# Projection and self-attention in one block, with the first two heads' scores between the last k and v tiles

**Trace summary.** How to read it: one execution, slowest core, us unless ns; L and a number is a source line. 1 busy time by engine, 2 the same in 40 slices (tenths; PEclk the granted TensorE clock), 3 DMA queues, 4 the chain that set the end, 5 groups by cost and what they waited for, 6 DMA issues and landing times. The chain is left out here.

```text
span 2255.6 us, 39284 instructions
## 1 busy us (share of the span) xinstructions
PE 2198.7 (97%) x12424; PEld 1887.3 (84%) x12424; DVE 1654.7 (73%) x2955; ACT 1094.6 (49%) x2426; POOL 972.6 (43%) x1098
## 2 busy tenths in 40 slices
PE   8999999999999899989999999989999999989997
PEld 7888788888888788988888888878888888879997
DVE  4865499999999644447777777777777777876664
ACT  4211199999999300354444443444444443344342
POOL 4464278888888766212222222212222222232221
PEclk9999989999999999999999999999999999999998
DMA  5444245444444263732122212263122221132111
GB/s 189 150 138 128 94 123 148 119 110 110 109 110 104 96 235 139 261 131 75 57 74 74 74 58 73 75 224 112 57 73 74 74 74 56 61 118 74 74 65 47
DMA packets 132795, 239.06 MB, mean 106 GB/s; under 512 B 49408, under 2 KB 58624, under 8 KB 132736
## 3 DMA queue, kind: packets, MB, share of 16 engines
q1 hardware_dynamic: 126400, 215.22, 30.6%
q10 hardware_dynamic: 6336, 23.07, 2.5%
HBM read 164.82 MB, written 52.43 MB: 96 GB/s over the span
## 5 line engine op out<-in xcount | busy, mean ns | idle before, releaser
L674 POOL TENSOR_TENSOR probs<-probs,share 128x128 f32<-128x128 f32 (+3 forms) x512 | 355.6, 725 | 69.3 <-DVE share L632 69.3
L1391 DVE TENSOR_TENSOR acc<-o_ps,acc 128x512 f32<-128x512 f32 x504 | 334.6, 686 | 67.0 <-PE o_ps L1225 59.5
L1467 POOL TENSOR_TENSOR xp<-xp,xshare 128x512 f32<-128x512 f32 x64 | 66.9, 1046 | 686.4 <-DVE xshare L1380 686.4
L1299 ACT CAST uh<-gu_ps 64x512 fp32r<-64x512 f32 x256 | 148.7, 581 | 296.7 <-PE gu_ps L1185 293.6
L570 ACT ACTIVATE probs<-sc,low 128x128 f32<-128x128 f32 (+3 forms) x512 | 285.6, 605 | 0.0
L1366 DVE TENSOR_TENSOR ul<-gu_ps,uh 64x512 fp32r<-64x512 f32 x256 | 176.2, 688 | 73.0 <-ACT uh L1299 71.2
L636 DVE TENSOR_TENSOR pTl<-tp,pTh 128x512 fp32r<-128x512 f32 (+1 forms) x256 | 208.7, 816 | 7.9 <-ACT pTh L575 2.6
L1195 PE MATMUL s_ps<-x1Th,gh 128*128 128x512 f32 x512 | 206.3, 403 | 2.3 <-DVE x1Tl L1397 2.3
L1225 PE MATMUL o_ps<-uh,xpTh 128*128 128x512 f32 x504 | 206.1, 409 | 2.2 <-DVE acc L1391 2.2
L1195 PE MATMUL s_ps<-x1Tl,gh 128*128 128x512 f32 x512 | 203.2, 397 | 0.0
L1195 PE MATMUL s_ps<-x1Th,gl 128*128 128x512 f32 x512 | 202.4, 395 | 0.0
(11 more groups left out here) (230 smaller groups left out, 5492.4 us busy)
## 6 DMA issues: line engine op xcount, KB each, us to landing
wq_raw<-in_wqT_dram SPq DMA_DIRECT2D x32, 1024.0 KB, 4.9
xwo_raw<-in_xa_wo_dram SPq DMA_DIRECT2D x32, 1024.0 KB, 4.9
qT<-qs SPq DMA_DIRECT2D x384, 64.0 KB, 1.8
x_raw<-in_xT_dram SPq DMA_DIRECT2D x32, 256.0 KB, 3.1
qs<-qk_hi SPq DMA_DIRECT2D x32, 256.0 KB, 2.0
qs<-qk_lo SPq DMA_DIRECT2D x32, 256.0 KB, 2.0
rest<-both SPq DMA_DIRECT2D x64, 128.0 KB, 2.2
attended<-both SPq DMA_DIRECT2D x64, 128.0 KB, 2.3
```

The source lines that it names most:

```text
L674: nc.gpsimd.tensor_tensor(s, s, share[:, j, q:q + 1].to_broadcast([P, PW[q]]), ALU.mult).then_inc(shared, 1)
L1391: nc.vector.tensor_tensor(a, sum_bank(n, t, j), a, ALU.add).then_inc(added[j], 1)
```

**Starting point.**

| | before |
|---|---|
| median of 3 runs | 2257.2 us |
| the profiled execution's own time | 2257.31 us |
| its span | 2255.6 us |
| TensorE busy | 2198.7 us (97%) |
| VectorE busy | 1654.7 us (73%) |
| ScalarE busy | 1094.6 us (49%) |
| GpSimd busy | 972.6 us (43%) |
| mean granted TensorE clock | 0.992 |
| TensorE waits in the first 420 us | 7.9 us, 4.3 us and 0.9 us |

**Task.**

```python
q = rope((x @ Wq).reshape(b, s, 32, 32).transpose(0, 2, 1, 3))
k = rope((x @ Wk).reshape(b, s, 8, 32).transpose(0, 2, 1, 3))
v = (x @ Wv).reshape(b, s, 8, 32).transpose(0, 2, 1, 3)
qg = q.reshape(b, 8, 4, s, 32)
scores = jnp.einsum('bkgqd,bkmd->bkgqm', qg, k) / np.sqrt(32)
attn = softmax(where(causal, scores, -inf))
out = jnp.einsum('bkgqm,bkmd->bkgqd', attn, v)
x = layernorm(x + merge_heads(out) @ Wo)
...                       # cross-attention and feed-forward part
```

**Patch.** The two stages become one block: `project_qkv` returns its five engine programs and they run ahead of those of `attend`. Heads 0 and 1 of the first group are scored after the last k tile and after the first v tile of the last batch; their minima and exponentials are placed between the work of the last tiles. Head 2 is scored after the last v tile, and head 3 between the two parts of head 0's transposes. The last k tile of each batch is rounded right after its own copy, not after the next tile's. At the start, 20 matmuls on constants run ahead of the first product, and the tables are spread and transposed after the first half of the first slice. GpSimd's memsets wait for the last stores of q and k.

```diff
@@ project_qkv
+        sb("totals_place", [P, 3 * GQ * TPB + 2 * P])
-        block = ctx.enter_context(nc.Block())
+        state.update(qkv_made=made, qkv_summed=summed, qkv_copied=copied, qkv_stored=stored, qkv_rest=rest)
...
-            pe.wait_ge(made, 6)
-            pe.wait_ge(cs_spread, 2)
-            for n in range(2):
-                for t in range(TPB):
-                    last = nc.tensor.transpose(ps[:, 6 + n, t * P:(t + 1) * P], raw[:, n, t * P:(t + 1) * P], ident[:])
-                last.then_inc(table_turned, 1)
+            pe.wait_ge(made, 8)
+            keep_busy(nc, c, pe, ps[:, 5, :], KEEP_START)
             for k in range(KD):
                 pe.wait_ge(x0_split, k + 1)
                 for u in range(NB8):
                     if u % 4 == 0:
                         pe.wait_ge(w_split, 2 * k + 1 + u // 4)
+                    if k == 0 and u == 4:
+                        pe.wait_ge(cs_spread, 2)
+                        for n in range(2):
+                            for t in range(TPB):
+                                last = nc.tensor.transpose(ps[:, 6 + n, t * P:(t + 1) * P], raw[:, n, t * P:(t + 1) * P], ident[:])
+                            last.then_inc(table_turned, 1)
...
                 last.then_inc(summed, 1)
+                if b == B - 1 and u >= NQK - 1 and u < NU - 1:
+                    if u == NQK - 1:
+                        pe.wait_ge(copied, len(units) - 4)
+                    state["score_head"](pe, u - NQK + 1)
...
+                    if b == B - 1 and u == NQK:
+                        state["raise_head"](act, 1)
...
-                if 1 <= u <= NQK:
+                if 1 <= u < NQK:
                     round_qk(r - 1)
+                if b == B - 1 and u == NQK - 1:
+                    state["raise_head"](act, 0)
+                if u == NQK - 1:
+                    round_qk(r)
...
                     last.then_inc(w_split, 1)
+                    if n == 0:
+                        spread_tables()
...
                 nc.vector.tensor_tensor(turned[:], by_cos[:], swapped[:], ALU.add).then_inc(added, 1)
+                if b == B - 1 and u == NQK - 1:
+                    state["lowest_head"](dve, 0)
                 if u == NQK - 1:
                     split_rest(r)
...
+KEEP_START = 20
+
+def keep_busy(nc, c, pe, bank, times):
+    for _ in range(times):
+        nc.tensor.matmul(bank[:, 0:2 * P], c.identb[:], c.maskb[:], start=True, stop=True)
@@ attend
+        def score_head(pe, j):
+            for u in range(UNITS):
+                score_by(pe)(0, 0, 0, j, u, first=True)
...
-            for j in range(GQ):
-                for u in range(UNITS):
-                    score(0, 0, 0, j, u, first=True)
-            for part in range(2):
-                turn_p(0, 0, part, first=True)
+            score_head(pe, 2)
+            pe.wait_ge(state["qkv_copied"], B * (NKV + 4) - 1)
+            turn_p(0, 0, 0, first=True)
+            score_head(pe, 3)
+            turn_p(0, 0, 1, first=True)
+            pe.wait_ge(state["qkv_copied"], B * (NKV + 4))
             pe.wait_ge(zeroed, 3)
...
+            raise_head(act, 2)
             act.wait_ge(zeroed, 3)
             stage_v_hi(0, first=True)
-            for j in range(GQ - 1):
-                for u in range(UNITS):
-                    exponent(0, j, u)
...
-            for j in range(GQ):
-                for u in range(UNITS):
-                    find_lowest(0, j, u)
-                if j:
-                    invert(0, j - 1)
+            for j in range(1, GQ):
+                lowest_head(dve, j)
+                invert(0, j - 1)
...
+            pool.wait_ge(state["qkv_summed"], (B - 1) * (NKV + 4))
+            pool.wait_ge(state["qkv_rest"], B * (NKV + 2))
+            for stored in state["qkv_stored"]:
+                pool.wait_ge(stored, 16 * B * (NKV + 2))
             nc.gpsimd.memset(v_pad[:].bitcast(F32), 0.0).then_inc(zeroed, 1)
@@ decoder_layer
                 @block.tensor
                 def _(pe):
+                    qkv[2](pe)
                     first[2](pe)
                     second[2](pe)
...
```

More of the change, by code:

```diff
@@ L58, with project_qkv @@
 SPLIT3 = ((0, 0), (0, 1), (1, 0))
-def project_qkv(nc, c, xT, wqkv, rope, qs, ks, vs, first_group):
+def project_qkv(nc, c, xT, wqkv, rope, qs, ks, vs, first_group, state):
     NU, NQK = NKV + 4, NKV + 2
@@ L105, in q_or_k, with qkv_sync @@
             return half_of[:, half * WH + at:half * WH + at + P]
-        @block.sync
-        def _(sp):
+        def qkv_sync(sp):
             def load_x(b, k):
@@ L162, in _, with qkv_gpsimd @@
                 sp.wait_ge(v_stored[s], 16 * 2 * B)
-        @block.gpsimd
-        def _(pool):
+        def qkv_gpsimd(pool):
             nc.gpsimd.memset(ones[:], 1.0).then_inc(made, 1)
@@ L200, in _, with qkv_tensor @@
                     split_x(b + 1, u)
-        @block.tensor
-        def _(pe):
+        def qkv_tensor(pe):
             def add_qk(b, u, n, k):
@@ L240, in _, with qkv_scalar @@
                 last.then_inc(summed, 1)
-        @block.scalar
-        def _(act):
+                if b == B - 1 and u >= NQK - 1 and u < NU - 1:
+                    if u == NQK - 1:
+                        pe.wait_ge(copied, len(units) - 4)
+                    state["score_head"](pe, u - NQK + 1)
+        def qkv_scalar(act):
             def round_qk(r):
@@ L278, in _, with qkv_vector, spread_tables @@
                         nc.scalar.activation(raw[:, r % 2], ps[:, n % NB8, :], ACT.Copy, scale=-SA_SCALE).then_inc(copied, 1)
-                if 1 <= u <= NQK:
+                if 1 <= u < NQK:
                     round_qk(r - 1)
[L282 to L287, removed]
+                if b == B - 1 and u == NQK - 1:
+                    state["raise_head"](act, 0)
+                if u == NQK - 1:
+                    round_qk(r)
+        def qkv_vector(dve):
+            def spread_tables():
+                dve.wait_ge(cs_loaded, 16)
+                for n in range(2):
+                    nc.vector.tensor_copy(raw[:, n].rearrange("p (t j d) -> p t j d", j=GQ, d=HD),
+                                          cs[:, :, n].unsqueeze(2).to_broadcast([P, TPB, GQ, HD])).then_inc(cs_spread, 1)
             for k in range(KD):
@@ L318, in _ @@
                 nc.vector.tensor_tensor(turned[:], by_cos[:], swapped[:], ALU.add).then_inc(added, 1)
+                if b == B - 1 and u == NQK - 1:
+                    state["lowest_head"](dve, 0)
                 if u == NQK - 1:
                     split_rest(r)
+        return qkv_sync, qkv_gpsimd, qkv_tensor, qkv_scalar, qkv_vector
 class Constants:
@@ L410, in attend @@
         v_pad = sb("v_pad", [P, 2, TPB, 7, HD], F32R)
+        probs = sb("probs", [P, GQ, PALL])
         both, rest = sb("both", [P, 2, L]), sb("rest", [P, 2, L])
-        probs = sb("probs", [P, GQ, PALL])
         pT = [sb(f"pT{n}", [P, 2, TALL], F32R) for n in ("h", "l")]
@@ L478, in attend_sync, with score_by @@
             shift(NG - 1, 1, 1)
-        def attend_tensor(pe):
+        def score_by(pe):
             def score(n, slot, lap, j, u, first=False):
@@ L498, in score, with attend_tensor @@
                     nc.tensor.matmul(bank(j, u)[:, PW[u + 1] - P:PW[u + 1]], c.identb[:], c.maskb[:, 0:P], start=False, stop=True).then_inc(scored, 1)
+            return score
+        def score_head(pe, j):
+            for u in range(UNITS):
+                score_by(pe)(0, 0, 0, j, u, first=True)
+        def attend_tensor(pe):
+            score = score_by(pe)
             def turn_p(n, j, part, first=False):
@@ L552, in attend_tensor, with exponent_by, exponent, raise_head @@
             step(NG - 1, NG // 2 - 1, 1, last=True)
+        def exponent_by(act):
+            def exponent(n, j, u):
+                act.wait_ge(lowest, UNITS * (GQ * n + j) + u + 1)
+                for q in ((0, 1), (2,), (3,))[u]:
+                    nc.scalar.activation(probs[:, j, PO[q]:PO[q] + PW[q]], block_of(j, q), ACT.Exp, bias=low[:, j, q:q + 1], scale=-1.0,
+                                         accum_out=total[:, j, q:q + 1]).then_inc(raised, 1)
+            return exponent
+        def raise_head(act, j):
+            for u in range(UNITS):
+                exponent_by(act)(0, j, u)
         def attend_scalar(act):
+            exponent = exponent_by(act)
             def stage_v_hi(n, first=False):
@@ L565, in copy_out @@
                 nc.scalar.copy(both[:, half, :], out_ps[:]).then_inc(out_copied, 1)
[L567 to L571, removed]
             def split_hi(n, j, part):
@@ L616, in attend_scalar, with lowest_by @@
                 split_w_hi(k)
[L618 to L621, removed]
+        def lowest_by(dve):
             def find_lowest(n, j, u):
@@ L628, in find_lowest, with lowest_head, attend_vector, stage_v_lo @@
                     nc.vector.tensor_reduce(low[:, j, u + 1:u + 2], bank(j, u)[:, 0:PW[u + 1]], AX.X, ALU.min).then_inc(lowest, 1)
+            return find_lowest
```

(17 more changed lines are left out.)

**Forecast.** The prediction took TensorE, busy 97% of the span, as the bound, and both changed places as its ramps. 2257.2 - 1.8 (start) - 9 (boundary) = 2246.4 us; predicted 2246 us, range 2241 to 2251 us.

**After the run.** About level: a run takes 0.35% less time than it did.

| | before | after |
|---|---|---|
| median time | 2257.34 us | 2250.36 us (2246.79 to 2250.82) |
| ratio to before, 95% interval | | 0.9965 [0.9953, 0.9977] |
| profiled execution, span | 2257.31 us, 2255.6 us | 2250.63 us, 2248.9 us |
| first product with v starts at | 294.52 us | 285.96 us |

By the medians the kernel is 7.0 us faster, by the ratio, which is to runs of the kernel before on the same chip, 7.9 us. The median is of six executions; one of them took 2424.02 us at a mean granted clock of 0.843 and stands outside the range and the ratio. The other five lie in two groups, 2246.79 and 2247.75 us, and 2250.10 to 2250.82 us; the profiled execution is one of the second.

What follows compares the result with a forecast made beforehand.

Steps and rivals of the forecast that it cites:

- the sum: Whole kernel: 2257.2 us less 1.8 us at the start and 9 us at the boundary, giving 2246.4 us.
- The boundary: Between last v product and first product with v: 19.5 us of pipeline filling, to end about 9 us earlier, near 285-286 us.
- The steps up to head 0: At the boundary: last v tile ends about 277.5 us, some 2.4 us later; GpSimd has head 0 ready near 279 us.
- transposes and splits: At the boundary, after head 0 is ready near 279 us: they put the first product with v near 285 to 286 us.
- The next group's q: At the boundary: q of the next group also lands near 285 to 286 us, behind the v stores.
- The ramp runs at a granted clock of 0.50: At the boundary before the change: TensorE fills the pipeline for 19.5 us at a granted clock of 0.50.
- The start gives 1.8 us: Kernel start: first product near 7.6 us instead of 9.45 us, clock up sooner; gain about 1.8 us.
- the price that the prediction had named: Kernel start: ScalarE waits for the transposes before splitting the second slice, put at about 14.8 us.
- The loop behind moves as a whole: Behind the boundary: the loop is unchanged and keeps the whole lead of about 9 us.
- the rival of 0.1 us a head: Loop of 128 heads: 0.1 us a head longer, giving back 12.8 us, ending near 2259 us; slower given 0.03.

**Why the range held the time and the sum did not.**

The measured cause: the end of the block between the two stages is gone, and part of the next stage's first work now runs beneath the last v tiles. Before the change TensorE's first score started 4.58 us behind the last v product, and ScalarE stood idle for 6.49 us behind the last v copy, across the block end and GpSimd's memsets. With the stages in one block, and the scores still behind the last v tile, the first score started 0.12 us behind the last v product, and the way from the last k product to the first product with v fell from 31.12 to 26.47 us; from the first score on it was as long as before (14.7 and 14.9 us). That kernel took 2251.78 us instead of 2257.31 us; it also has the new start, which on its own did not change the time. With the first two heads moved ahead of the last v tiles as well the way fell to 23.56 us, and the kernel took 2250.36 us. So of the 7.56 us at the boundary 4.65 us come with the single block. Moving the heads adds 2.91 us in the trace; in the time the two kernels' intervals overlap.

- *The boundary: TensorE only fills the pipeline there, and the first product with v comes at 285 to 286 us.* It came at 285.96 us, but that is luck: the forecast left out any lead from the start, and the measured run had 1.0 us of it, so on the forecast's own time scale the product came at 286.96 us, 1 to 2 us late. The steps up to head 0 held. With the 1.0 us added back, the last v product came at 277.3 us (forecast: about 277.5) and head 0 was divided at 278.9 us (forecast: near 279). The step that failed is the last: transposes and splits were put at 6 to 7 us and took 8.0 us. TensorE waited 1.99 us for VectorE's split, and behind that wait ran 3.4 us at a granted clock of 0.50. With constant matmuls in that wait the clock stayed at 1.00, and the same stretch took 6.1 us. The next group's q, which the prediction named as landing then, was not what ended the wait, and no wait for q shows there.
- *That is about 9 us at the boundary, with 1.8 us at the start on top, and nothing lost behind.* Measured from the last k product the boundary gave 7.6 us, which is 1.4 us short; the low clock behind the wait accounts for 1.6 us by the run with constant matmuls. The start is 0.8 us short, and 1.9 us were lost in cross-attention. Together that is the step from a forecast 10.8 us to the 6.7 us between the spans of the two profiled executions.
- *The ramp runs at a granted clock of 0.50*, told as part of why it is long. For the old kernel this was not shown. When TensorE was kept busy across the block end, the first scores ran at full clock, TensorE waited 2.31 us for exponentials instead, and the first product with v stayed 19.5 us behind the last v product (time ratio 1.0000 [0.9990, 1.0009]); the later half of that ramp ran at the low clock again, so what it costs there is open. ScalarE's order was a cause: with the exponentials set ahead of its wait for the memsets, and nothing else changed, the ramp was 1.2 us shorter in the one execution taken.
- *The start gives 1.8 us.* The first product came 1.55 us earlier, and the k products ended 1.0 us earlier in the profiled run. The transposes that were put behind the first half slice take 1.03 us there, and the second slice's split then lets TensorE wait 0.47 us, the price that the prediction had named. On its own the new start moved the k products by 2.0 us and the time not at all (1.0001 [0.9992, 1.0011]): 1.0 us went into a longer block end. The old start varies by as much: two executions with it made 9 and 4 products at the slow pitch of 0.43 us before TensorE reached 0.23 us, and over four profiled executions with each start the means differ by 0.8 us. The Trainium skill, "TensorE: Matmul & The Clock Gate", section "What's actually happening", says that the number of slow matmuls at a kernel's start varies from run to run; these two traces agree, with 9 and 4.
- *The loop behind moves as a whole.* True of self-attention (8.6 us ahead at its first and at its last product with v), so the rival of 0.1 us a head did not come. It is not true of the rest: of a lead that had grown to 9.5 us, 1.4 us were lost where the clock dropped to a mean of 0.66 over 5 us behind the next block end (1.00 before, after an idle stretch of the same 2.2 us), and 1.4 us at the half of cross-attention, where waits for rows from HBM took 2.6 us instead of 1.4 us.

The sum was thus 11 us against a measured 7.0 us; the range, 2241 to 2251 us, holds 2250.36 us near its edge. Two executions of the changed kernel, at 2246.79 and 2247.75 us, came close to the sum of 2246.4 us, and no trace of them was taken, so what they did otherwise is open. Why the two places in cross-attention took longer in the profiled run is open too. The stretch with the rows from HBM took 19.0 us before and 20.4 us after, but 18.9 us with one block and the heads behind the last v tile, and 20.5 us with the new start alone, with the same code. Nothing here shows that the change itself costs it.

**What to carry to other kernels.**

When a stage ends and the next one has to fill a pipeline, look for what keeps each engine from the next stage's first work, even where the busiest engine is another. Here it was first the end of the block, 4.58 us between the last old product and the first score, and behind it ScalarE's wait for memsets that its exponentials did not need, 1.2 us. Ending the block costs every engine that has work ready, so let the next stage's first work run beneath the old one's tail, and order each engine's queue so that a wait for something not yet needed stands behind the work that is. Compare a forecast time and a measured one from the same mark, or a lead from elsewhere (here 1.0 us) makes a late step look on time.

**What the runs showed of the hardware.**

- An idle stretch of 2.2 us on TensorE at the same place in the program was followed by a full clock in one execution (1.00, the kernel before) and by half the clock for some of the next 5 us in another (0.66, the changed kernel). The same work took 9.0 us and 10.4 us.
- Behind the idle 4.29 us of the block end, with the exponentials set ahead of the memsets, TensorE worked 11.60 of the next 11.75 us, and its granted clock was 0.50 throughout.
- Constant matmuls in a wait of 1.99 us kept the clock at 1.00 and made the ramp 1.6 us shorter. Across a block end, 4.1 us of them gave nothing, as the faster TensorE only met a wait of 2.31 us for ScalarE and lost the clock behind that.
- ScalarE works in the order of its queue: in the changed kernel head 0's first transposes were done at 278.7 us, but their split started at 280.13 us, without idle time behind head 2's last exponential (from 279.17 us) and the cast of v. The Trainium skill, "TensorE: Matmul & The Clock Gate", section "Architectural detail: the array is 16× 32×32, not 1× 128×128", calls ScalarE's and VectorE's queues strict FIFO; the trace agrees, with these 1.4 us.
